# Ranks copied after the key rotation, tokens normalised on ScalarE

## The edit

ScalarE gets `normalise`: it adds the negated mean (an operation per tile of 128 tokens), waits for its own four results, and multiplies them by the reciprocal standard deviation (four more). It does this for batch b + 1 between its copy of xT of batch b and its wait for the logits of b. VectorE loses `normalise` and gains one operation that negates all means. The copy of the ranks goes from the end of `route` to behind `rotate`; `route` now ends by waiting for its own selection.

```diff
+            def normalise(b, c):
+                if b > 1:
+                    act.wait_ge(s_xst[c], 16 * (b // 2))
+                    act.wait_ge(s_tr, b - 1)
+                for t in range(TB):
+                    tt = TB * b + t
+                    nc.scalar.activation(xnorm[:, c, t, :], xin[:, tt, :], ACT.Identity, bias=nmean[:, tt:tt + 1]).then_inc(s_ms, 1)
+                act.wait_ge(s_ms, TB * (b + 1))
+                for t in range(TB):
+                    tt = TB * b + t
+                    ins = nc.scalar.activation(xnorm[:, c, t, :], xnorm[:, c, t, :], ACT.Copy, scale=rstd[:, tt:tt + 1])
+                ins.then_inc(s_xn, 1)
+
+            act.wait_ge(s_rs, 1)
+            normalise(0, 0)
...
                 ins.then_inc(s_xt, 1)
+                if b < B - 1:
+                    normalise(b + 1, 1 - c)
                 act.wait_ge(s_lg, b + 1)
...
-            prep(nc.vector.reciprocal(rstd[:], rstd[:]))
-
-            def normalise(b, c, h):
...
-                    ins = nc.vector.tensor_scalar(
-                        xnorm[:, c, t, :], xt_, meanvar[:, bass.ds(tt, 1), 0], rstd[:, bass.ds(tt, 1)],
-                        ALU.subtract, ALU.mult)
-                ins.then_inc(s_xn, 1)
+            prep(nc.vector.tensor_scalar(nmean[:], meanvar[:, :, 0], -1.0, None, ALU.mult))
+            nc.vector.reciprocal(rstd[:], rstd[:]).then_inc(s_rs, 1)
...
                 ins.then_inc(s_sel, 1)
-                dve.wait_ge(s_rk, b + 1)
-                nc.vector.tensor_copy(slot[:, bass.ds(TB * b, TB), :].rearrange("p t e -> p (t e)"),
-                                      psR[:, c, 0:TB * E]).then_inc(s_rkc, 1)
+                dve.wait_ge(s_sel, b + 1)
                 dve.wait_ge(s_scu, b + 1)
...
+            def ranks_in(b, c):
+                dve.wait_ge(s_rk, b + 1)
+                nc.vector.tensor_copy(slot[:, TB * b:TB * b + TB, :].rearrange("p t e -> p (t e)"), psR[:, c, 0:TB * E]).then_inc(s_rkc, 1)
+
             dve.wait_ge(s_kc, 16 * (3 + HU))
-            normalise(0, 0, 0)
             for b in range(B):
-                if b < B - 1:
-                    normalise(b + 1, 1 - b % 2, (b + 1) // 2)
                 route(b, b % 2)
                 if b > 0:
                     low_parts(b - 1)
                 rotate(b)
+                ranks_in(b, b % 2)
             low_parts(B - 1)
```

More of the change, by code:

```diff
@@ L43, in front @@
         rstd = sb("rstd", [P, NT], F32)
+        nmean = sb("nmean", [P, NT], F32)
         identf = sb("ident_front", [P, P], F32)
@@ L115, in front @@
         s_xn = sem("xn_ready")
+        s_ms = sem("mean_taken")
+        s_rs = sem("rstd_ready")
         s_xst = [sem(f"xn_stored{c}") for c in range(2)]
```

## What the kernel has to compute

```python
xn = (x - mean(x)) / sqrt(var(x) + 1e-5)            # per token, 256 wide
k = rope(xn @ W_k.T)                                # 16 heads of 16
k1 = k.reshape(..., 16, 32 * 16) @ k_lod1.T         # one key for each block of 32
scores = sigmoid(xn @ gate_weight.T)                # 32 experts
sfc = scores + bias
# the best 4 of 8 groups by their largest sfc, then the best 6 experts in them
tw = 2.5 * scores[topk] / scores[topk].sum()
x = x + attention(xn) + experts(xn, topk, tw) + shared(xn)
```

## The kernel as it stood

| what | value |
|---|---|
| median of 3 runs | 2887.14 us (2885.72 to 2894.32) |
| profiled execution, its own time | 2893.51 us |
| span in the profile | 2891.9 us |
| mean granted TensorE clock, share of full | 0.888 |
| busy share PE, DVE, ACT, POOL | 80%, 61%, 34%, 39% |
| granted clock from 140 to 180 us, in the batches of `front` | 0.67 |
| busy from 140 to 180 us: PE, DVE, ACT | 29.56, 24.87, 6.80 us |

### Its profile

One profiled execution on the slowest core, in us unless ns is written; L12 is line 12 of the kernel. 1 busy time (PEld: TensorE's weight loads), 2 busy tenths in 40 slices (PEclk: granted clock), 3 DMA queues, 4 the chain that ended last, 5 costly groups with the idle time before them and its releaser, 6 DMA issues. The chain is left out here.

```text
span 2891.9 us, 50878 instructions
## 1 busy us (share of the span) xinstructions
PE 2319.0 (80%) x15937; PEld 1771.1 (61%) x15938; DVE 1754.5 (61%) x5929; ACT 973.2 (34%) x2190; POOL 1126.5 (39%) x1384
## 2 busy tenths in 40 slices
PE   2676636888888888929999999994888887887886
PEld 1455424566656655629999999983555565565564
DVE  5656568756665666404553333337777777777764
ACT  1111102444444444412333333321443343343443
POOL 0000016766666650004443333331436446445444
PEclk9667756999999999969999999995998999998998
DMA  5112146666666664155555555546666666656652
GB/s 149 66 66 88 66 138 176 177 180 182 178 172 178 170 154 80 37 230 161 169 170 171 168 170 170 170 151 137 145 133 136 141 137 139 142 127 138 131 129 77
DMA packets 283103, 411.96 MB, mean 142 GB/s; under 512 B 42234, under 2 KB 201859, under 8 KB 282028
## 3 DMA queue, kind: packets, MB, share of 16 engines
q1 hardware_dynamic: 182094, 223.00, 31.3%
q0 software_dynamic: 43824, 119.60, 15.1%
q10 hardware_dynamic: 57010, 67.19, 6.6%
HBM read 238.39 MB, written 172.43 MB: 142 GB/s over the span
## 5 line engine op out<-in xcount | busy, mean ns | idle before, releaser
L1172 PE MATMUL psS_h<-kst_h,qst_h 128*128 128x512 f32 (+3 forms) x1024 | 437.4, 447 | 86.1 <-DVE m_h L1578 52.0
L648 POOL COPY wtile<-w_gate_up 128x512 f32 x416 | 256.9, 647 | 605.8 <-PE psG L616 384.5
L1578 DVE TENSOR_REDUCE m_h<-psS_h 128x1 f32<-128x512 f32 (+2 forms) x768 | 365.2, 504 | 194.3 <-PE psS_h L1177 182.1
L1031 POOL DMA_INDIRECT xs_d<-xns_h,idx_h x384 | 385.5, 1004 | 205.4 <-issue 112.4
L1067 POOL DMA_INDIRECT yk_h<-y_d,gidx_h x384 | 378.8, 987 | 119.1 <-issue 108.9
L616 PE MATMUL psG<-xT,wtile 128*128 128x128 f32 x3328 | 407.4, 276 | 0.0
L1191 PE MATMUL psS_h<-qst_h,kst_h 128*128 128x512 f32 (+3 forms) x1024 | 397.7, 411 | 3.0 <-ACT p0T_h L1383 1.4
L1383 ACT ACTIVATE p1T_h<-psS_h 128x512 f32<-128x512 f32 x384 | 230.7, 603 | 498.4 <-PE psS_h L1196 496.2
L616 PEld LDWEIGHTS psG<-xT,wtile 128*128 128x128 f32 x3328 | 389.7, 193 | 0.5 <-DVE xT L684 0.4
L1172 PEld LDWEIGHTS psS_h<-kst_h,qst_h 128*128 128x128 f32 x1024 | 217.0, 212 | 127.4 <-DVE m_h L1578 62.4
L690 DVE TENSOR_TENSOR hT<-gate,psG 128x256 f32<-128x256 f32 x208 | 87.7, 421 | 298.1 <-ACT gate L660 298.1
(11 more groups left out here) (178 smaller groups left out, 4035.3 us busy)
## 6 DMA issues: line engine op xcount, KB each, us to landing
xrow<-xs_d SPq DMA_DIRECT2D x208, 256.0 KB, 2.7
y_d<-yrow ACTq DMA_DIRECT2D x208, 256.0 KB, 2.1
kst_h<-k_split SPq DMA_DIRECT2D x256, 128.0 KB
qst_h<-q_split SPq DMA_DIRECT2D x256, 128.0 KB
k_split<-ksp SPq DMA_DIRECT2D x64, 256.0 KB
q_split<-split_h SPq DMA_DIRECT2D x64, 256.0 KB, 2.3
xin<-in_x SPq DMA_DIRECT2D x16, 512.0 KB, 6.2
xn_d<-xnorm SPq DMA_DIRECT2D x16, 512.0 KB, 4.6
```

The source lines that it names most:

```text
L648: nc.gpsimd.tensor_copy(wtile[:, j, i], w_all[:, :, bass.ds(cols["v"][2 * j + i], 2 * I)]).then_inc(s_wt[i], 1)
L1031: nc.gpsimd.indirect_dma_start(xs_d, bass.IndirectOffsetOnAxis(ap=idx[:, c, t, k:k + 1], axis=0), xns[:, c, t, :], None).then_inc(s_sc[c], 16)
L1172: nc.tensor.matmul(psS[:, j, at:at + n], qst[c][:, h, P * t:P * t + P], kst[c][:, h, 0:n], start=True, stop=False)
L1578: ins = nc.vector.tensor_reduce(m[:, heads[0], t:t + 1], psS[:, j, at:at + n], AX.X, ALU.max)
```

## A guess before measuring

It took a ring of waits through three engines to bound the front batches: a pair falls from 41.1 to 33.5 us, 57 us over 7.5 pairs, less about 2 us; 2887 - 55 = 2832 us, predicted 2830, range 2785 to 2868.

## Timing with the edit

New time over old: 0.9756, so faster.

The median fell from 2890.73 us (4 runs, the first three among them) to 2817.2 us (2806.36 to 2826.31, 4 runs): a ratio of 0.9756, 95% interval 0.9725 to 0.9786, or 73.5 us less. The profiled execution took 2820.45 us, with a span of 2818.8 us.

The account below looks back on a forecast made before the run.

Parts of the forecast that it names:

- a ring through three engines: Front batches: waits between TensorE's ranks and VectorE's rotation and next tokens set the pace, 20.55 us a batch, 41.1 a pair.
- the change cuts the ring twice: Front batches: rotation stops waiting for ranks and ScalarE makes the tokens; the 7.57 us wait in every second batch goes.
- eight operations of ScalarE: ScalarE's normalisation of the next batch, beside the logits: eight operations of 128x256, estimated at 3 to 4 us.
- VectorE, with 12.3 us a batch: Front batches: VectorE's work without its 6.87 us wait and 1.4 us of normalising, staying below TensorE's.
- the first normalisation: Start of the batches: the first normalisation costs about 2 us more.
- The sum, 55 us: Whole kernel: 57 us saved over 7.5 pairs, about 2 us lost at the first normalisation; 2887 - 55 = 2832 us.
- a denser TensorE: Front batches: TensorE with less idle time may be granted a higher clock level, down to a pair of 28 us.
- The way to the other side: Front batches: TensorE stays at the lower level, block keys 14.7 us, pair some 43.5 us, kernel 2905 us; slower 0.07.

## Afterwards

### Why the prediction was right, and what it sized too small

The main cause of the 73.5 us is that VectorE's rotation of the keys no longer stands between a batch's ranks and the next batch's logits. TensorE's idle time in the batches of `front` fell from 102.2 to 37.5 us, and 62.3 us of that was one wait, that of the transposes for normalised tokens. With the copy of the ranks moved and nothing else changed the kernel took 2818.76 us, a ratio of 0.977 to before.

- *That a ring through three engines sets the pace (TensorE's ranks, then VectorE's copy, rotation and next tokens, then TensorE again), with 7.57 us of TensorE's idle time in every second batch.* Right. These waits were 62.3 us in 15 batches and are zero now; the prediction had 57 us.
- *That the change cuts the ring twice.* The two cuts are worth very different amounts, and the prediction did not part them. Moving the copy alone ended the batches 65.4 us earlier, where both parts together gave 69.8 us. Normalising on ScalarE alone took 2878.42 us, ratio 0.998: the wait for tokens went, and the logits' wait for xT, the copied transposes, grew from 17.5 to 66.2 us, since ScalarE, in its order, holds the next xT behind the high part of the keys, which waits for the rotation. With the copy moved and VectorE normalising one batch earlier the kernel took 2818.16 us, as fast as the changed one.
- *That eight operations of ScalarE take 3 to 4 us beside the logits.* Right: four take 1.71 us and the next four 1.71 us. Each measures 508 or 496 ns. The Trainium skill, "ScalarE: Activation LUTs", section "What ACT_TABLE_LOAD costs", gives about 280 ns plus 0.833 ns an element with a pointer operand; estimated from it, 256 elements take 493 ns, and the trace agrees.
- *That VectorE, with 12.3 us a batch, stays below TensorE.* Right: it still waits 48.3 us in all for ranks.
- *That the first normalisation costs 2 us.* It cost 3.3 us. From ScalarE's square root to the first `sfc`, the first result of `route`, before took 9.6 us and the changed kernel 12.9 us; the variants with VectorE normalising took 9.6 us too, the one with ScalarE alone 12.9 us. The first xT comes 2.3 us later, and another 0.9 us arise as ScalarE normalises the second batch ahead of its first scores. By luck the batches began only 2.1 us later: the statistics ended 1.2 us sooner in the profiled execution after.
- *The sum, 55 us.* Too small by 18 us, for the following terms. The waits for tokens came to 62.3 us instead of 57 us: eight of 6.8 to 7.6 us, where the prediction counted 7.5, and six of 0.4 us in the other batches. The rest it left out. The last ranks no longer wait 5.3 us for their selection. The wait of the block keys for the last rotation fell by 1.3 us (6.3 to 5.0 us). On the other side the wait for xT grew by 4.2 us. TensorE's busy time, put at no change although the prediction said that the clock's level would move the time most, fell by 7.2 us: logits and transposes run more often at the higher of the clock's two levels (logits 372 to 318 ns each, transposes 358 to 299 ns), and the key projection less often (919 to 1009 ns). Before, each of the eight long waits was followed by transposes and logits at the lower level (1.97 and 3.62 us). 62.3 + 5.3 + 1.3 - 4.2 + 7.2 = 71.9 us in the batches, less 2.1 us at their start. Another 3.3 us lie behind `front`, where the change touches nothing; that stretch took 2482.7 to 2504.3 us in the five kernels' traces, so these 3.3 us say nothing. Together they are the 73.1 us between the two profiled spans.
- *That a denser TensorE may be granted more, down to 28 us a pair.* Only a little: the granted clock in the batches went from 0.71 to 0.74 while TensorE's busy share went from 70% to 86%, and the mean pair took 31.7 us (238.0 us in 7.5 pairs, first to last `sfc`).
- *The way to the other side: TensorE at the lower level throughout, with 14.7 us for the block keys of a pair.* It did not come: the block keys took 7.4 to 7.8 us in the first seven pairs, where they had taken 7.4 us, and 13.9 us in the last one, as before.

### What to carry to other kernels

The engine named at the end of a long wait is only the last link: before moving its work elsewhere, follow the ring to the operation that closes it, here one copy of 0.29 us on VectorE that waited some 7 us for the ranks with the rotation, which doesn't need them, behind it. Put such a consumer behind the work that doesn't need it. If only the last link is moved, the wait comes back under another name.

### What the runs showed of the hardware

A fuller TensorE did not keep the higher clock. The rows show its two levels: eight transposes take 1.05 us at the higher one and 1.97 us at the lower, 16 logit matmuls 1.97 and 3.62 us, and four matmuls of the key projection 1.98 and 3.78 us. In the timeline after, the transposes at 146.48 us run at the higher level (1.05 us). The level falls within the logits behind them (2.52 us; the granted clock is 0.75 from 148.70 to 151.20 us), with 1.16 us of idle time ahead of them, and the projection right after takes 3.76 us at a granted clock of 0.50, the lower level. Over all batches the projection slowed from 919 to 1009 ns a matmul though TensorE idled less.

Idle time alone does not put the kernels in order. With the copy moved alone, and so 13.5 us of waits for tokens left, the projection took 910 ns, and TensorE's whole busy time was 223.2 us instead of 227.0 us. With the copy moved and VectorE normalising one batch earlier, and so none of these waits left, it took 958 ns, and the busy time was 220.3 us, the shortest. Why the level falls at this place, no run isolates.

Changing between the sigmoid and the two new functions cost ScalarE no table load: after the one of 1283 ns ahead of the first scores none shows up in the batches. The Trainium skill, "ScalarE: Activation LUTs", section "Table sets: the hidden batching unit", says that copy and identity lie in every set, and the trace agrees.
